# Two adaLN transformer layers on eight cores: loads and table parts between shuffles, layer-1 modulation applied after the transpose, denominators from the matmul, and a new order of steps

**Profile.** How to read it: one execution, slowest core, us unless ns; L and a number is a source line. 1 busy time by engine, 2 the same in 40 slices (tenths; PEclk the granted TensorE clock), 3 DMA queues, 4 the chain that set the end, 5 groups by cost and what they waited for, 6 DMA issues and landing times.

```text
span 272.8 us, 6537 instructions; the slowest of 8 cores (267.4 to 272.8 us)
## 1 busy us (share of the span) xinstructions
PE 243.3 (89%) x2423; PEld 179.8 (66%) x2423; DVE 206.6 (76%) x460; ACT 133.9 (49%) x238; POOL 133.3 (49%) x158
## 2 busy tenths in 40 slices
PE   8797696599899899897889999889999969999994
PEld 5573583257476577574667777678766758977773
DVE  2347987778989998999998788757774486778882
ACT  2354254566577756845446676834253433131330
POOL 3216210859963988839796733133121985501211
PEclk9989989689999999999999999999999999999999
DMA  5993533894341032301322000000000000000001
GB/s 138 291 221 85 159 90 72 212 225 129 81 130 29 8 75 67 80 12 39 79 60 60 2 0 2 2 0 4 0 2 0 4 0 2 2 0 0 4 10 29
DMA packets 17017, 16.39 MB, mean 60 GB/s; under 512 B 2886, under 2 KB 13650, under 8 KB 16986
## 3 DMA queue, kind: packets, MB, share of 16 engines
q1 hardware_dynamic: 16826, 15.91, 23.9%
q10 hardware_dynamic: 160, 0.07, 0.1%
HBM read 9.37 MB, written 0.31 MB: 35 GB/s over the span
## 4 chain that ended last, share of the span: by engine, by line
PE 43%; DVE 16%; DMA 11%; POOL 6%; issue 6%; DVEq 6%; SPq 5%; ACT 4%; ACTq 0%; POOLq 0%
PE ps_s L614 8%; DMA table<-modulation 6%; SPq L441 5%; PE ps_s L573 4%; DMA x_all<-in_x 3%; PE ps_m L621 3%; PE ps_m L690 3%; PE ps_m L632 3%; DVE rcs L972 3%; DVE nmx L986 3%; PE ps_m L608 2%; DVEq L1001 2%; PE ps_m L646 2%; POOL rcs L373 2%; POOL probs L1216 2%
## 5 line engine op out<-in xcount | busy, mean ns | idle before, releaser
L357 POOL TENSOR_TENSOR p_lo<-probs 128x512 f16<-128x512 f32 x49 | 51.7, 1073 | 30.2 <-ACT probs L797 30.2
L614 PE MATMUL ps_s<-blank 128*128 128x256 f16 x402 | 49.7, 273 | 1.8 <-ACT probs L797 1.8
L614 PEld LDWEIGHTS ps_s<-blank 128*128 128x128 f16 x402 | 38.8, 98 | 8.0 <-ACT probs L797 2.0
L986 DVE TENSOR_REDUCE nmx<-ps_m 128x2 f32<-128x1024 f32 x32 | 38.1, 1219 | 7.0 <-PE ps_m L544 6.9
L621 PE MATMUL ps_m<-blank 128*128 128x256 f16 x217 | 32.2, 306 | 12.0 <-DVE rcs L972 5.0
L797 ACT ACTIVATE probs<-ps_s 128x1024 f32<-128x1024 f32 x32 | 32.7, 1021 | 15.6 <-PE ps_s L573 15.5
L621 PEld LDWEIGHTS ps_m<-blank 128*128 128x128 f16 x217 | 22.5, 109 | 20.6 <-DVE rcs L972 5.9
L573 PE MATMUL ps_s<-q,k 64*128 64x256 f32 x256 | 32.9, 376 | 0.0
L972 DVE TENSOR_TENSOR rcs<-ps_m,cossin 128x1024 f32<-128x1024 f32 x24 | 28.2, 1216 | 5.5 <-PE ps_m L475 5.5
L592 PEld LDWEIGHTS ps_o<-v_hi,probs 128*128 128x128 bf16 x256 | 23.2, 98 | 5.7 <-issue 5.1
L573 PEld LDWEIGHTS ps_s<-q,k 64*128 64x128 f32 x256 | 24.6, 189 | 2.9
(11 more groups left out here) (220 smaller groups left out, 520.7 us busy)
## 6 DMA issues: line engine op xcount, KB each, us to landing
k<-rcs SPq DMA_DIRECT2D x64, 64.0 KB, 2.0
table<-modulation SPq DMA_DIRECT2D x2, 1280.0 KB, 13.3
x_all<-in_x SPq DMA_DIRECT2D x8, 256.0 KB, 5.3
q<-rcs SPq DMA_DIRECT2D x32, 64.0 KB, 2.0
cossin<-in_cossin SPq DMA_DIRECT2D x1, 512.0 KB, 10.3
probs<-in_wq SPq DMA_DIRECT2D x1, 512.0 KB, 11.1
wo<-in_wo SPq DMA_DIRECT2D x1, 512.0 KB, 7.0
rcs<-in_wmod SPq DMA_DIRECT2D x1, 384.0 KB, 10.7
```

What stands on the lines that cost most here:

```text
L357: return engine.tensor_tensor(lo, p, p.bitcast(BF16)[:, 1:2 * L:2], ALU.subtract)
L614: nc.tensor.matmul(ps_s[:, 0, 0:256], blank[:, 0:128], blank[:], start=True, stop=True)
L986: nc.vector.tensor_reduce(nmx[:, b % 2, jj, :, m], banks(j), axis=X, op=ALU.max, negate=True).then_inc(emptied(j), 1)
```

**Starting point.**

| what | before |
|---|---|
| median of 3 runs | 273.26 us |
| profiled execution | 274.81 us |
| its span, slowest core (5) | 272.8 us |
| spans of all cores | 267.4 to 272.8 us |
| mean granted TensorE clock, by core | 0.967 to 0.987 |
| busy: PE, DVE | 243.3 us (89%), 206.6 us (76%) |
| busy: ACT, POOL | 133.9 us (49%), 133.3 us (49%) |
| DMA | 16.39 MB, 17017 packets |
| table from DRAM | 2 issues of 1280 KB, 13.3 us to landing |
| chain that ended last | PE 43%, DVE 16%, DMA 11%, SP issue 5% |

**Computes.**

```python
mod = (silu(c) @ wmod).reshape(8, 6, 1, 128)
sa, ca, ga, sb, cb, gb = ...
ga = sign(ga) * max(|ga|, 0.25)          # gb alike
x = x + ga * attn(layernorm(x) * (1 + ca) + sa)
x = x + gb * ffn(layernorm(x) * (1 + cb) + sb)
```

**Modification.**

- Loads that stood in one block ahead of SP's list become steps of it (X.1, WM, WQ, CS, XO, WO, LA, FZ, LB, LW). The table is sent in four parts, one by row tile (TB.0 to TB.3), each with a semaphore of its own. It has 8 rows by sequence instead of 10.
- x and wo are laid out on the host as they lie in SBUF. x has the partition first.
- The modulation's weights and rows lie in the table's own space, no longer in `rcs` and `p_lo`, so K.0 on DVE and L.0.* lose their waits.
- The statistics F0 and LA go from DVE (bn_stats, bn_aggr) to ACT (two activations that sum by row).
- Layer 1's attention: the modulation is computed transposed in MD.1 (two small matmuls) and applied on ACT with the eviction after the transpose; LM on DVE becomes one operation.
- The exponentials of layer 1 stand beside the products in `p_prod`, so that PE's sum over the 8 sequences also gives the 16 denominators (144 columns instead of 128). `p_prod` has 3 buffers instead of 2, and `s_prod` lies in k32's space.
- The order of all five engines is new. Blank matmuls up to the first B step: 170 before, 94 after; between there and the end of layer 0's attention the rest of J: 47 before, 64 after; JS: 402 before, 377 after.

```diff
-        wmod = rcs[:].rearrange("p a s t l -> p (a s t l)")[:, 0:12 * D].rearrange("p (l n) -> p l n", l=2)
-        raw_lo = p_lo[0:B].rearrange("p a k c -> p (a k c)").bitcast(F32)
-        mod8 = raw_lo[:, 0:12 * D].rearrange("p (l c) -> p l c", l=2)
+        flat = table[:].rearrange("p n l j d -> p (n l j d)")
+        wmod = flat[:, 0:12 * D].rearrange("p (l n) -> p l n", l=2)
+        mod8 = flat[0:B, 12 * D:24 * D].rearrange("p (l c) -> p l c", l=2)
...
     "SP": (
-        "X.4 X.5 KD.0.0 KD.0.1 QD.0.0 QD.0.1 TB KD.1.0 KD.1.1 X.6 KD.2.0 X.7 KD.2.1 QD.1.0 QD.1.1 KD.3.0 FL KD.3.1 "
...
+        "X.1 WM X.2 WQ CS X.3 WO LA FZ LB KD.0.0 KD.0.1 QD.0.0 QD.0.1 KD.1.0 MO XO X.4 KD.1.1 X.5 TB.0 X.6 LW "
+        "KD.2.0 KD.2.1 QD.1.0 QD.1.1 KD.3.0 KD.3.1 X.7 TB.1 FL KD.4.0 KD.4.1 QD.2.0 QD.2.1 KD.5.0 KD.5.1 TB.2 "
+        "KD.6.0 TB.3 KD.6.1 PL QD.3.0 QD.3.1 KD.7.0 KD.7.1 FO.1.0 FO.1.1 FO.1.2 FO.1.3"
...
     "PE": (
-        "J.0.29 CT J.1.27 MT HT.0 J.2.48 MD.0 MD.1 K.0 HT.1 J.3.10 Q.0 V.0.0 J.4.8 V.1.0 J.5.48 B.0.0.0 J.6.4 "
-        "B.0.0.1 J.7.3 K.1 HT.2 HT.3 B.0.1.0 J.8.4 B.0.1.1 K.2 J.9.4 M.0.0 C.0.0.0 WT.0.0 J.10.4 C.0.0.1 Q.1 "
...
+        "J.0.29 CT J.1.3 MT J.2.20 HT.0 J.3.16 MD.0 MD.1 HT.1 J.4.5 K.0 J.5.5 V.0.0 J.6.2 Q.0 V.1.0 J.7.9 HT.2 K.1 "
+        "J.8.5 B.0.0.0 B.0.0.1 HT.3 B.0.1.0 B.0.1.1 J.9.13 M.0.0 K.2 C.0.0.0 Q.1 C.0.0.1 WT.0.0 J.10.2 WT.0.1 "
...
+                elif kind == "TB":
+                    n = a[0]
                     sp.wait_ge(mod_out, 16)
                     for h in range(2):
+                        sp.dma_start(table[OWN * h:OWN * (h + 1), n, :, :, :].rearrange("p l j d -> p l (j d)"),
+                                     scratch.rearrange("b (l c) -> b l c", l=2)[2 * n + h:2 * n + h + 1, :, 2 * D:]
+                                     .to_broadcast([OWN, 2, 4 * D])).then_inc(table_in[n], 16)
...
                     if r == 0:
                         dve.wait_ge(ld_rope, 16)
-                        wait_full(dve, ("MD", 1))
...
                     dve.wait_ge(exp_done, 4 * b + i // 2 + 1)
-                    if b == 0:
-                        dve.wait_ge(tables_sent, 32)
                     low_half(nc.vector, b, i).then_inc(did["lo", "DVE"], 1)
...
+            def tile_stats(n, mv1):
+
+                nc.scalar.drain()
+                nc.scalar.activation(junk[:], x_own[:, n, :], ACT.Copy, scale=-1.0 / D, accum_out=mv1[:, n, 0:1])
+                nc.scalar.drain()
+                return nc.scalar.activation(junk[:], x_own[:, n, :], ACT.Square, bias=mv1[:, n, 0:1],
+                                            accum_out=mv1[:, n, 1:2])
...
-                    modulated(h1[:, n % 2, :], x_own[:, n, :], l_mv[:, n, 0:1], l_rs[:, n, 1:2], table[:, n, 5, :],
-                              table[:, n, 4, :]).then_inc(h1_ok, 1)
+                    nc.vector.tensor_scalar(h1[:, n % 2, :], x_own[:, n, :], l_mv[:, n, 0:1], l_rs[:, n, 1:2], ALU.add,
+                                            ALU.mult).then_inc(h1_ok, 1)
...
-                    nc.scalar.activation(hT1[:, n % 2, :], bank(j)[:, 0:128], ACT.Copy)
-                    nc.scalar.activation(hT1d[:, n % 2, :, :, :], bank(j)[:, 0:128].rearrange("p (h e) -> p h e", h=2)
-                                         .unsqueeze(2).to_broadcast([D, 2, 2, OWN]), ACT.Copy).then_inc(emptied(j), 1)
...
+                        last = nc.scalar.activation(hT1[:, n % 2, 2 * h:2 * h + 2, :],
+                                                    bank(j)[:, OWN * h:OWN * (h + 1)].unsqueeze(1).to_broadcast([D, 2, OWN]),
+                                                    ACT.Identity, bias=modT1[:, 0, 2 * n + h:2 * n + h + 1],
+                                                    scale=modT1[:, 1, 2 * n + h:2 * n + h + 1])
...
-                        last = nc.tensor.matmul(bank(j)[:, 0:D], ident[:], p_prod[:, n % 2, s, :], start=(s == 0),
+                        last = nc.tensor.matmul(bank(j)[:, 0:D + H1], ident[:], p_prod[:, n % NW, s, :], start=(s == 0),
                                                 stop=(s == B - 1))
...
-                    dve.wait_ge(prob_ok, n + 1)
-                    nc.vector.tensor_reduce(den1[:, n, 0, :], prob[:, n, :, :].rearrange("p s h -> p h s"), axis=X, op=ALU.add)
-                    nc.vector.drain()
-                    nc.vector.reciprocal(den1[:, n, 1, :], den1[:, n, 0, :])
-                    nc.vector.drain()
                     wait_full(dve, ("PS", n))
+                    nc.vector.reciprocal(den1[:, n, :], bank(("PS", n))[:, D:D + H1])
```

More of the change, by code:

```diff
@@ L140 @@
 SHARED_KINDS = EARLY_KINDS + ("L",)
+MOVING_KINDS = ("KD", "QD")
 def latest(*counts):
@@ L188, in program @@
         c_sb, cT = sb("c_sb", [B, 2, D]), sb("cT", [D, 2, B])
-        modT = sb("modT", [D, 2, B])
-        table = sb("table", [128, NT, 10, D])
+        modT, modT1 = sb("modT", [D, 2, B]), sb("modT1", [D, 2, B])
+        table = sb("table", [128, NT, 2, 4, D])
         w_gu = [sb(f"w_gu{f}", [D, 2, INNER]) for f in range(2)]
@@ L203, in program @@
         veps, rstd, shift = sb("veps", [128, 2, KT]), sb("rstd", [128, 2, KT]), sb("shift", [128, 2, KT])
-        half, eps = sb("half", [128, KT]), sb("eps", [128, KT])
+        half, eps, eps_sum = sb("half", [128, KT]), sb("eps", [128, KT]), sb("eps_sum", [128, 1])
         xhat = sb("xhat", [128, KT, D])
@@ L225, in program @@
         wkv_raw = raw[:, 2048:2560].rearrange("p (s n) -> p s n", s=2)
-        wmod = rcs[:].rearrange("p a s t l -> p (a s t l)")[:, 0:12 * D].rearrange("p (l n) -> p l n", l=2)
-        raw_lo = p_lo[0:B].rearrange("p a k c -> p (a k c)").bitcast(F32)
-        mod8 = raw_lo[:, 0:12 * D].rearrange("p (l c) -> p l c", l=2)
-        sgn, mag = (raw_lo[:, k:k + 2 * D].rearrange("p (u d) -> p u d", u=2) for k in (12 * D, 14 * D))
-        f_st, f_mv, f_rs = sb("f_st", [128, NT, 6]), sb("f_mv", [128, NT, 2]), sb("f_rs", [128, NT, 2])
+        flat = table[:].rearrange("p n l j d -> p (n l j d)")
+        wmod = flat[:, 0:12 * D].rearrange("p (l n) -> p l n", l=2)
+        mod8 = flat[0:B, 12 * D:24 * D].rearrange("p (l c) -> p l c", l=2)
+        sgn, mag = (flat[0:B, k:k + 2 * D].rearrange("p (u d) -> p u d", u=2) for k in (24 * D, 26 * D))
+        f_mv, f_rs, junk = sb("f_mv", [128, NT, 2]), sb("f_rs", [128, NT, 2]), sb("junk", [128, D])
         f_s1, f_s2 = sb("f_s1", [128, NT, 2, KB]), sb("f_s2", [128, NT, 2, IB])
@@ L261, in program @@
         o_n1, oT1, y1 = (spare[:, k * NT:(k + 1) * NT, :] for k in range(3))
-        h1, hT1 = spare[:, 3 * NT:3 * NT + 2, :], spare[:, 3 * NT + 2:3 * NT + 4, :]
-        l_st, l_mv, l_rs = sb("l_st", [128, NT, 6]), sb("l_mv", [128, NT, 2]), sb("l_rs", [128, NT, 2])
-        hT1d = sb("hT1d", [D, 2, 2, 2, OWN])
+        h1 = spare[:, 3 * NT:3 * NT + 2, :]
+        l_mv, l_rs = sb("l_mv", [128, NT, 2]), sb("l_rs", [128, NT, 2])
+        hT1 = sb("hT1", [D, 2, 4, OWN])
         qg = sb("qg", [128, NT, NQ])
@@ L270, in program @@
         late = probs[:].rearrange("p a k c -> p (a k c)")
-        s_prod = late[:, 0:2 * B * D].rearrange("p (u s d) -> p u s d", u=2, s=B)
-        p_prod = late[:, 2 * B * D:4 * B * D].rearrange("p (u s d) -> p u s d", u=2, s=B)
-        score, prob = (f_w[:, k * NT * B * H1:(k + 1) * NT * B * H1].rearrange("p (n s h) -> p n s h", n=NT, s=B)
-                       for k in range(2))
-        mx1, den1 = sb("mx1", [128, NT, H1]), sb("den1", [128, NT, 2, H1])
+        s_prod = over_k[:, 0:2 * B * D].rearrange("p (u s d) -> p u s d", u=2, s=B)
+        p_prod = late[:, 0:NW * B * (D + H1)].rearrange("p (u s c) -> p u s c", u=NW, s=B)
+        score = f_w[:, 0:NT * B * H1].rearrange("p (n s h) -> p n s h", n=NT, s=B)
+        mx1, den1 = sb("mx1", [128, NT, H1]), sb("den1", [128, NT, H1])
         ps_s = ps("ps_s", [128, 2, 512])
@@ L283, in program @@
         ld_xs = [sem(f"ld_x{b}") for b in range(B)]
-        ready, silu_ok, modT_ok, mod8_ok, mod_out, tables_sent, w_hi_ok, w_lo_ok, picked_ok, pick_ok, blank_ok = (
-            sem(n) for n in "ready silu_ok modT_ok mod8_ok mod_out tables_sent w_hi_ok w_lo_ok picked_ok pick_ok blank_ok".split())
+        ready, silu_ok, modT1_ok, modT_ok, mod8_ok, mod_out, w_hi_ok, w_lo_ok, picked_ok, pick_ok, blank_ok = (
+            sem(n) for n in "ready silu_ok modT1_ok modT_ok mod8_ok mod_out w_hi_ok w_lo_ok picked_ok pick_ok blank_ok".split())
         ln_stat, ln_rstd, ln_x = (sem(n) for n in "ln_stat ln_rstd ln_x".split())
@@ L288, in program @@
         rope_hi = sem("rope_hi")
+        table_in = [sem(f"table_in{n}") for n in range(NT)]
         k_in = [[sem(f"k_in{u}_{m}") for m in range(2)] for u in range(NK)]
@@ L373, in early, with shuffled @@
             engine.tensor_tensor(cos_part, cos_part, sin_part, ALU.subtract if i == 0 else ALU.add).then_inc(signal, 1)
+        def shuffled(eng, kind, a):
+            u, m = a
+            turn = rope[kind[0], u] % 2
+            if kind == "KD":
```

(170 more changed lines are left out.)

46 lines of the change are left out of this document (12 added, 34 removed), and 94 rows, old and new, of the table ORDER.

**Forecast.** The prediction took the kernel up to 59 us to be bound by a thin chain, not an engine. From 273.3 us it took off 8 for the start and 3 for the tail: 262 us, range 253 to 271.

**Outcome.** The kernel now needs 3.6% less time.

| what | before | after |
|---|---|---|
| median of 4 runs | 273.07 us | 263.11 us (262.94 to 263.63) |
| ratio to before, 95% interval | | 0.9643 [0.9622, 0.9664] |
| profiled execution, its span | 274.81, 272.8 us | 263.15, 261.4 us |
| busy: PE, DVE | 243.3, 206.6 us | 235.8, 200.1 us |
| busy: ACT, POOL | 133.9, 133.3 us | 142.9, 139.9 us |

The kernel became 3.6% faster, some 9.8 us.

The account below looks back on a forecast made before the run.

Parts of the forecast that it names:

- a thin chain: Start, up to 59 us: the kernel is bound by a chain of waits, not by an engine.
- the middle: DVE busy 37.08 of 40 us, PE 36.34; an early start cannot shorten it; about 1 us gained and 1 us lost.
- The step of the blank matmuls: Ahead of the first score bound: blank matmuls fall from 170 to 94, at 0.113 us each 8.6 us of PE work.
- the start's 8 us: Gain taken for the start, with loads and shuffles still queued on one engine; upper bound nearer 15 us.
- a possible extra: Start: upper bound nearer 15 us if the first exponential follows the first bound more closely than 17 us.
- Two readings: Start: first rotated q reaches ACT at 42.04 us; first rotary product, at 24.14, waits for the modulation's shared buffer.
- The table's wait: Start: the low halves' wait for the table ends almost with the first exponential; removing it alone gives under 1 us.
- The tail: Less DVE normalisation and denominator work, more PE columns, 25 fewer blank matmuls worth at most 2.8 us; 3 us taken.

**Why the total was right and its parts were not.**

The kernel went from 273.07 to 263.11 us where 262 was forecast. Two parts of the sum were off in opposite directions and cancelled, which is luck.

- **What bounds the start.** The prediction said that up to the first exponential a thin chain bounds the kernel, and that the middle cannot be shortened. That held: the first exponential comes 10.2 us sooner (means of the cores), the middle is 1.0 us longer, the rest 0.6 us shorter.
- **The main cause.** The gain is the earlier start, and its largest single part is the order of work between the first projections and the first exponential. With that order alone put back, the kernel loses 8.6 of its 9.8 us (0.9957 of before instead of 0.9643), with the first score bound where it was and the third 6.2 us later. In the old order the second k is converted on ACT behind a transpose that waits for a projection that waits for the first bounds; in the new one this work fills the gap in which the rotated q is still being shuffled. From the first bound to the first exponential it is 17.3 us in the kernel before, 10.8 in the changed one and 19.3 with the order put back, but 11.4 with the loads put back alone and 9.3 with the blank matmuls. So the order is the part that shortens this stretch; as the run with the old order is 2.0 us slower there than the kernel before, 8.6 us is likely too high a price, and the 6.5 us won there are the nearer figure.
- **The step of the blank matmuls.** The prediction put the start's 8 us down to 76 fewer blank matmuls on the path (8.6 us) and left the order as a possible extra. But the first bound, ahead of which all 76 stood, came only 3.7 us sooner, and the other 6.5 us came behind it, from work that was named but not counted. With the 76 put back alone the kernel lost 6.8 us, with the loads put back alone 2.0, and with order, loads and blanks put back together 12.6, less than the sum of 17.4. With the old order put back, blanks and loads together were worth 4.0 us, so the 8.6 us of the sum are not what fewer blanks alone would have given the kernel before. The start was sized at 8 us where it measured 10.2.
- **Two readings.** The prediction took the rotated q that reaches ACT at 42.04 us for the first one. It was the second; the first reached ACT at 39.53. And it said that the first rotary product waits for the modulation to leave its shared buffer. With that wait removed from the kernel before, the product started at 21.56 us instead of 21.65: it waited for PE's first K products, behind the modulation's matmuls.
- **The table's wait.** "Under 1 us" for removing it alone held: the kernel before with the modulation moved to the table's space and those waits gone took 1.0002 of its time.
- **The middle.** No net change was forecast; the stretch grew from 118.1 to 119.1 us. Which of its new steps costs that was not isolated.
- **The tail: the step that failed.** 3 us were forecast and 0.6 came. One reason was shown. PE waits 2.0 us for POOL's products ahead of the first sum of layer 1; on five of eight cores its clock then falls and the sum takes 3.5 to 3.9 us instead of 2.2. The stretch from the last exponential to the end is 93.8 to 94.2 us on the three undisturbed cores and 96.0 to 96.5 on the other five. With 17 more blank matmuls there the fall is gone on all cores and the kernel takes 261.57 us; the prediction had counted fewer blank matmuls in the tail as a gain of up to 2.8 us. The kernel before had a similar wait, 2.3 us, and the fall on three of eight cores (96.8 to 97.0 us against 95.3). Without it the tail's edits give 1.4 us, still half of what was forecast. Part of the rest lies ahead of that sum: from the last exponential to it, the kernel takes 44.84 us before and 45.36 after, within 0.03 us on every core, so this part grew by 0.5 us where it should have shrunk; behind the sum some 2.0 us are won on cores without the fall (50.5 and mostly 48.5 us). A likely reason for the 0.5, not tested by a run: for the last tile the statistics on ACT take 1.04 us until POOL's next step starts (195.00 to 196.04 on the slowest core), where bn_stats and bn_aggr on DVE took 0.63 (206.92 to 207.55).

**What to carry to other kernels.**

Where engines run fixed lists, look at the first pass for the item that many lists wait for, and ask of each list what stands ahead of it without being needed: work for the next batch belongs into the gap of a transfer, not between the steps of a chain. Moving such an order means looking at all lists: the same order set into the older kernel made it 2.2% slower, and there POOL stood behind work that DVE now did later. Filler work is not free and not useless: 34 blank matmuls held up, for 3.0 us, a matmul whose input was there, and 17 more in front of one that was not ready took 1.5 us off the kernel. Prices found by undoing one part at a time need not add up: 17.4 us one by one were 12.6 together.
